# Two transformer layers with modulated norms: who issues the store and the read back of three pairs of modulation rows

**Profile.** How to read it: one execution, slowest core, us unless ns; L and a number is a source line. 1 busy time by engine, 2 the same in 40 slices (tenths; PEclk the granted TensorE clock), 3 DMA queues, 4 the chain that set the end, 5 groups by cost and what they waited for, 6 DMA issues and landing times. The chain is left out here.

```text
span 227.9 us, 3839 instructions; the slowest of 8 cores (220.0 to 227.9 us)
## 1 busy us (share of the span) xinstructions
PE 200.5 (88%) x1430; PEld 134.5 (59%) x1430; DVE 121.0 (53%) x343; ACT 92.9 (41%) x177; POOL 80.6 (35%) x110
## 2 busy tenths in 40 slices
PE   4988987999984997999899789989989899899994
PEld 4755663544431465887597677655655555557781
DVE  1612479746480068878781367555675440127642
ACT  4813474556715122110122532567646368711110
POOL 6700032000899335600230000415999910123500
PEclk9999999799996799999999958999999999999999
DMA  6997895933893540055027600019000020000002
GB/s 161 260 295 268 245 318 174 294 103 95 267 184 104 148 179 0 0 179 192 0 70 189 251 0 0 3 24 298 3 1 3 0 93 4 0 3 0 0 0 92
DMA packets 13907, 25.64 MB, mean 113 GB/s; under 512 B 2029, under 2 KB 5121, under 8 KB 13890
## 3 DMA queue, kind: packets, MB, share of 16 engines
q1 hardware_dynamic: 13602, 25.40, 36.7%
q10 hardware_dynamic: 288, 0.01, 0.1%
HBM read 24.34 MB, written 0.54 MB: 109 GB/s over the span
## 5 line engine op out<-in xcount | busy, mean ns | idle before, releaser
L771 ACT ACTIVATE PR<-K 128x512 f32<-128x512 f32 (+2 forms) x48 | 24.3, 526 | 14.5 <-PE K L1504 14.2
L899 DVE TENSOR_REDUCE mpad<-X 128x1 f32<-128x512 f32 x32 | 20.9, 686 | 10.8 <-PE X L1181 10.8
L1481 PE MATMUL X<-KS,QS 96*128 96x512 f32 (+1 forms) x64 | 22.0, 405 | 5.0 <-DVE mpad L1027 4.2
L685 ACT ACTIVATE PR<-K 128x512 f32<-128x512 f32 x32 | 18.2, 596 | 9.7 <-PE K L1199 9.4
L1027 DVE CUSTOM_DVE_ANT_0 war<-X,maskq 128x384 f32<-128x384 f32 (+3 forms) x32 | 15.0, 488 | 12.7 <-PE X L1481 12.6
L1199 PE MATMUL K<-QS,KS 128*128 128x512 f32 x32 | 15.8, 509 | 5.7 <-ACT PR L685 3.9
L1502 PE MATMUL K<-QS,KS 128*128 128x512 f32 (+2 forms) x48 | 18.8, 415 | 0.0
L1027 DVE CUSTOM_DVE_ANT_0 wqk<-X,maskq 128x512 f32<-128x512 f32 (+3 forms) x32 | 15.0, 489 | 6.4 <-PE X L1481 6.2
L1481 PEld LDWEIGHTS X<-KS,QS 96*128 96x128 f32 x64 | 11.8, 211 | 8.8 <-DVE mpad L1027 7.6
L481 POOL TENSOR_TENSOR vareps<-mv,epscol 128x1 f32<-128x1 f32 x14 | 2.7, 190 | 38.1 <-DVE mv L806 38.1
L1181 PE MATMUL X<-KS,QS 96*128 96x512 f32 x32 | 13.8, 453 | 0.8 <-DVE mpad L899 0.7
(11 more groups left out here) (285 smaller groups left out, 443.9 us busy)
## 6 DMA issues: line engine op xcount, KB each, us to landing
wmod<-in_wmod SPq DMA_DIRECT2D x10, 1024.0 KB, 11.2
wmod<-in_wmod SPq DMA_DIRECT2D x4, 512.0 KB, 8.6
wmod<-mod_rows SPq DMA_DIRECT2D x3, 512.0 KB, 3.7
x<-in_x SPq DMA_DIRECT2D x4, 256.0 KB, 4.2
wbase<-in_wbase SPq DMA_DIRECT2D x1, 1024.0 KB, 14.5
gate<-mod_rows SPq DMA_DIRECT2D x2, 512.0 KB, 5.5
wq<-in_wq SPq DMA_DIRECT2D x1, 1024.0 KB, 10.0
wo<-in_wo SPq DMA_DIRECT2D x4, 256.0 KB, 11.4
```

Source lines behind the costliest of these rows:

```text
L685: act.activation(pr_slots[:, u % PR_SLOTS, :], bank(f"e0.{u}")[:, :], ACT.Exp).then_inc(drain(f"e0.{u}"), 1)
L771: act.activation(PR[:, kh % 2, o:o + w], bank(f"e1.{u}")[:, 0:w], ACT.Exp, scale=HD1 ** -0.5)\
L899: dve.tensor_reduce(maxima_of(s % 2, 0)[:, qt, k:k + 1], bank(job)[:, :], AX.X, ALU.max).then_inc(drain(job), 1)
L1481: mm = pe.matmul(bank(job)[:, o:o + w], QS[0:STACK, g, pr, tq, :], KS[0:STACK, 2 * g + k, 0:w], start=True, stop=True)
```

**Timings so far.**

| | before |
|---|---|
| median of 3 runs | 232.3 us (232.1 to 242.55) |
| the profiled execution | 230.05 us |
| its span (core 6, the slowest; the cores 220.0 to 227.9) | 227.9 us |
| TensorE matmul busy | 200.5 us (88%) |
| VectorE busy | 121.0 us (53%) |
| ScalarE busy | 92.9 us (41%) |
| GpSimd busy | 80.6 us (35%) |
| sync queue (q1) | 13602 packets, 25.40 MB, 36.7% of 16 engines' span |
| ScalarE's queue (q10) | 288 packets, 0.01 MB, 0.1% |

**Task.**

```python
def reference(...):                       # cut to its frame
    x = L0_attn_x
    mod = (_silu(L0_c) @ L0_wmod).reshape(L0_c.shape[0], 6, 1, -1)
    sa, ca, ga, sb, cb, gb = (mod[:, 0], ..., mod[:, 5])
    ga = (2 * (ga >= 0) - 1) * jnp.maximum(jnp.abs(ga), 0.25)
    gb = (2 * (gb >= 0) - 1) * jnp.maximum(jnp.abs(gb), 0.25)
    h = _layernorm(x, axis=-1) * (1 + ca) + sa
    x = x + ga * _L0_attn_ref(h, ...)     # softmax over all 512 tokens
    h = _layernorm(x, axis=-1) * (1 + cb) + sb
    x = x + gb * _L0_ffn_ref(h, ...)      # dense + 8 low-rank experts by a router
    mod = (_silu(L1_c) @ L1_wmod).reshape(L1_c.shape[0], 6, 1, -1)
    ...                                   # the same six rows for layer 1
    x = x + ga * _L1_attn_ref(h, ...)     # causal, grouped heads
    h = _layernorm(x, axis=-1) * (1 + cb) + sb
    x = x + gb * _L1_ffn_ref(h, ...)
    return x
```

**Change tried.** Store and read back become two functions that take the engine. ScalarE issues the three stores after the exponentials of units 4, 10 and 26, and the three read backs after those of units 7, 13 and 29; it waits there for the store itself. The sync queue keeps pairs 4 and 5.

```diff
--- before.py
+++ after.py
@@ -73,6 +73,8 @@
 
 BETWEEN0 = [ (3, "mx", 1), (6, "mx", 2), (9, "ms", 2),
             (14, "mx", 3), (22, "mx", 4), (23, "pk", 0), (25, "ms", 3),]
+ROWS_OUT0 = {4: 1, 10: 2, 26: 3}
+ROWS_TO_ALL0 = {7: 1, 13: 2, 29: 3}
 UNITS1 = KV * len(KM1)
 
 BETWEEN1 = [(0, "q", 2), (1, "mx", 0, 1), (1, "q", 3), (4, "sk", 1, 2), (5, "sq", 2, 0), (6, "sq", 2, 1),
@@ -352,6 +354,24 @@
 
             return [slice(0, D // 2), slice(D // 2, D)] if u == UT - 1 else [slice(0, D)]
 
+        def rows_out(eng, n):
+
+            if n in GATE_PAIRS:
+                eng.wait_ge(s_gate, n // 3 + 1)
+            else:
+                drained(eng, f"ms{n}")
+            eng.dma_start(t_rows[n - 1].rearrange("(j m) -> j m", j=4), modraw[n][0:P:STRIP, :]).then_inc(ld[f"put{n}"], 16)
+
+        def rows_to_all(eng, n):
+
+            eng.wait_ge(ld[f"put{n}"], 16)
+            if n in GATE_PAIRS and n // 3:
+                eng.wait_ge(s_wog, 1)
+                eng.wait_ge(s_bg, 1)
+            dst = gate[:, :, :].rearrange("p a n -> p (a n)") if n in GATE_PAIRS else wmod[:, n % 2, 0, :]
+            eng.dma_start(dst, t_rows[n - 1].rearrange("(a n) -> a n", a=1).to_broadcast([P, 2 * D]))\
+                .then_inc(ld["gate" if n in GATE_PAIRS else f"rows{n}"], 16)
+
         block = ctx.enter_context(nc.Block())
 
         @block.sync
@@ -377,21 +397,6 @@
                     sp.dma_start(wmod[:, n % 2, h, :], chunks(t[f"wmod{layer}"])[:, h, kinds[0] * D:(kinds[1] + 1) * D])\
                         .then_inc(ld_mod[n % 2], 16)
 
-            def rows_to_all(n):
-
-                layer = n // 3
-                if n in GATE_PAIRS:
-                    sp.wait_ge(s_gate, layer + 1)
-                else:
-                    drained(sp, f"ms{n}")
-                sp.dma_start(t_rows[n - 1].rearrange("(j m) -> j m", j=4), modraw[n][0:P:STRIP, :]).then_inc(ld[f"put{n}"], 16)
-                sp.wait_ge(ld[f"put{n}"], 16)
-                if n in GATE_PAIRS and layer:
-                    sp.wait_ge(s_wog, 1)
-                    sp.wait_ge(s_bg, 1)
-                dst = gate[:, :, :].rearrange("p a n -> p (a n)") if n in GATE_PAIRS else wmod[:, n % 2, 0, :]
-                sp.dma_start(dst, t_rows[n - 1].rearrange("(a n) -> a n", a=1).to_broadcast([P, 2 * D]))\
-                    .then_inc(ld["gate" if n in GATE_PAIRS else f"rows{n}"], 16)
 
             for q in range(TT):
                 sp.dma_start(x[:, q, :], t["x"][q * P:(q + 1) * P, :]).then_inc(ld[f"x{q}"], 16)
@@ -418,7 +423,6 @@
             sp.dma_start(maskq[:, N - P:N], t["maskq"]).then_inc(ld["consts"], 16)
             sp.dma_start(maskk_f[:, :], t["maskk"]).then_inc(ld["consts"], 16)
             load_pair(3)
-            rows_to_all(1)
             sp.dma_start(wk1[:, :, :], chunks(t["wk1"])).then_inc(ld["kvq1"], 16)
             sp.dma_start(wq1[:, :, :], chunks(t["wq1"])).then_inc(ld["kvq1"], 16)
             sp.dma_start(wv1[:, :, :], chunks(t["wv1"])).then_inc(ld["kvq1"], 16)
@@ -426,8 +430,6 @@
                 sp.dma_start(wo1[r * STRIP:(r + 1) * STRIP, :, :], t["wo1"][r * P:(r + 1) * P, :].rearrange("(g n) m -> n g m", n=STRIP))\
                     .then_inc(ld["wo1"], 16)
 
-            rows_to_all(2)
-            rows_to_all(3)
             sp.wait_ge(s_wlo, CH)
             sp.dma_start(wbase[:, :, :], chunks(t["wW1"])).then_inc(ld["w1"], 16)
             sp.wait_ge(s_bg, 1)
@@ -440,12 +442,14 @@
             for odd in range(2):
                 sp.dma_start(xq[odd * OWN:(odd + 1) * OWN, :, :], x[0:OWN, odd::2, :]).then_inc(ld["xq"], 16)
             load_pair(5)
-            rows_to_all(4)
+            rows_out(sp, 4)
+            rows_to_all(sp, 4)
             filled(sp, "q1.1")
             sp.dma_start(wQK[:, :, :], chunks(t["wQK1"])).then_inc(ld["wqk1"], 16)
             filled(sp, "k1")
             sp.dma_start(wA1[:, :, :], chunks(t["wA1"])).then_inc(ld["a1"], 16)
-            rows_to_all(5)
+            rows_out(sp, 5)
+            rows_to_all(sp, 5)
             for u in range(UT):
                 parts = column_parts(u)
                 for i, part in enumerate(parts):
@@ -684,6 +688,10 @@
                 filled(act, f"e0.{u}")
                 act.activation(pr_slots[:, u % PR_SLOTS, :], bank(f"e0.{u}")[:, :], ACT.Exp).then_inc(drain(f"e0.{u}"), 1)
                 between(BETWEEN0, u, {"ms": mod_rows, "mx": maxima0, "pk": lambda g: None})
+                if u in ROWS_OUT0:
+                    rows_out(act, ROWS_OUT0[u])
+                if u in ROWS_TO_ALL0:
+                    rows_to_all(act, ROWS_TO_ALL0[u])
                 if u == 20:
                     raw_values("pv0.0", 0)
             raw_values("pv0.1", 1)
```

**After the run.** The edit cost 2.4% of the run time.

| | before | changed |
|---|---|---|
| median | 232.2 us | 237.35 us |
| lowest and highest run | 230.54, 242.55 us | 236.32, 238.6 us |
| ratio of the times, 95% interval | | 1.0242 [1.0171, 1.0314] |
| the profiled execution | 230.05 us | 236.32 us |
| span of its slowest core | 227.9 us (core 6) | 234.2 us (core 7) |

By the ratio the kernel became slower by 2.4%, between 1.7 and 3.1. Some executions show a lower granted clock on one or both dies and take longer (the 242.55 us above is one): ratios, and means over cores, leave them out.

A forecast was written before the change was run, and what follows sets the result against it. The prediction took layer 0's attention as bound by TensorE, busy nearly throughout and fed through score banks that ScalarE empties, with ScalarE setting the pace near the loop's end. Sum: 232.3 - 6.0 + 1.5 = 227.8 us, range 224.8 to 232.4 us.

The forecast's parts named there:

- The removed wait: Layer 0's attention: pair 2's store no longer queues behind layer 1 weights, giving back 3.9 + 2.1 = 6.0 us.
- 2.1 us of clock: Behind TensorE's gap, 72 to 78 us, granted clock 0.58: full clock saves 2.5 us, of which 2.1 counted.
- The waits put at 1.5 us together with the issues: ScalarE in layer 0's attention: six DMA issues mostly hidden, two store waits of some tenths each; 1.5 us taken off.
- its way to end slower: ScalarE's stores share transfer engines with pair 3's 2 MB: about 8 us at unit 7, 238 us; slower over 2%: 0.07.
- The freed sync queue: Sync queue: layer 1 weights start earlier, claimed to be off the path; no time counted.
- The gate rows some microseconds earlier: Gate rows arrive some microseconds earlier, as the first read back no longer starts at 51.95 us; off the path.

**Why the prediction was wrong.**

**The main cause.** ScalarE issued each of the three 4 KB stores itself and three units later waited for it to land, in the middle of the loop that feeds TensorE. On the slowest core they landed 11.2, 7.3 and 5.7 us after their issue, beside the sync queue's weights (busy share of the transfer engines 0.86, 0.96 and 0.71 meanwhile). ScalarE stood for 14.8 us there and TensorE for 10.0 us behind it, where the slowest core of the kernel before had 6.26 and 3.88 us. The attention ended 5.4 us later and the kernel took 237.35 us instead of 232.2. Two runs show the cause. With nothing changed on ScalarE and only the sync queue's weights held until each store had landed, the mean wait of the cores fell from 11.1 to 3.8 us and the time came back to a ratio of 1.0035 to the kernel before, whose own mean wait was 4.9 us. With the same traffic and the three read backs moved to where their stores had long landed, ScalarE waited for none and the attention ended 10.6 us earlier. Within one execution of the changed kernel it is the same: the core that waited 5.0 us in all ended its attention at 80.2 us, the one that waited 14.0 us at 86.3. The granted clock belongs to the price of a wait: it fell to 0.55 and 0.61 behind TensorE's first two gaps, and from 34 to 90 us its mean over the cores was 0.91, against 0.95 before.

**The removed wait: right in kind.** The prediction said that pair 2's store, queued behind layer 1's weights, cost TensorE a 3.9 us gap and 2.1 us of clock, 6.0 us together. The change did remove that wait. Moving pair 2's store ahead of those weights on the sync queue, with ScalarE left alone, gave 0.9819 of the time [0.9744, 0.9894], about 4.2 us, so 6.0 was somewhat too much for the kernel's time. The clock did come back: from 50 to 90 us all eight cores were granted 1.00 in that run, where the kernel before had 0.91 on the four cores with the longest gaps. Cores gained very unequally. Their wait in the kernel before ran from 1.4 to 7.4 us. The attention of core 6, from which the 6.0 us were read, ended 6.9 us earlier (80.15 to 73.28) and that of core 0 8.0 us (80.17 to 72.21), but that of core 3 only 2.75 us (79.96 to 77.21), with a granted clock of 0.65 from 38 to 46 us, where nothing waited for a store. The time is that of the slowest core, which was now core 3, so it gets less than the core from which the 6.0 us were read.

**The waits put at 1.5 us together with the issues: the step that failed.** The prediction took 2.66 us for a store, from one that had little more than a single 512 KB transfer ahead of it (busy share 0.61 meanwhile), and 3.5 us from a load on ScalarE's queue near the start, and set these against 2.5 to 3 us between issue and read back. Both came from moments that were not those in which the stores would go out. It priced the waits for pairs 2 and 3 only; the wait at unit 7 for pair 1's store, 7.13 us on the slowest core and the longest of the three there, had no price in the sum. What the 1.5 us should have been can be estimated from two ratios to the kernel before: 1.0242 with the change, and 0.9819 with the old wait removed and ScalarE left alone. They are 4.2% apart, about 10 us. The mean ends of the attention in the two are 9.4 us apart.

The row that matched was in sight: the first store of the kernel before took 13.0 us, from 38.95 to 51.95. The prediction used it only for its way to end slower, about 8 us of wait at unit 7, some more at unit 13 and 238 us, and gave any end slower by over 2% a chance of 0.07. That way is what happened (waits of 7.13 and 4.39 us, and 237.35 us in all); only the third wait, 3.29 us, is missing in it. The store on ScalarE's queue took 11.2 us at the same place, and within 3.5 us with the traffic away. The Trainium skill, in "DMA: Bandwidth & Descriptors", "Issuing engines are not separate DMA queues", says that DMAs started by different engines "ultimately run on the same 16 DMA engines and interleave with each other". The two store times, 13.0 and 11.2 us, agree with sharing.

The packets in the traces show where the time goes. The store is four packets of 1 KB, each moved in 0.05 to 0.15 us, and its landing is that of the last. On core 7 of the changed kernel three of pair 1's packets moved at 45.15 to 45.82 us and the fourth only at 50.53, 0.65 us ahead of the read back; with the traffic held away all four moved 1.2 us after the issue. In the kernel before the first store's last packet moved at 51.34 us, 4.6 us behind the third. For the 3.4 us ahead of it 4 KB packets of weights ran one behind another, 22 of them, never two side by side, while the mean share of the transfer engines was already near nothing:

```profile
48.00:50.00 2.00, 2.00 (x26) 0.72 (x19) 0.46 (x1) 1.05 (x2) 0.00 (x0) 1.00 0.06 27
50.00:52.00 2.00, 2.00 (x17) 1.13 (x14) 1.22 (x5) 1.09 (x2) 0.00 (x0) 1.00 0.04 17
```

One sixteenth is 0.06, so this looks like a single engine of the 16 that still had a backlog. Which engine a packet is on the traces don't say.

**The freed sync queue: taken as harmless, and it wasn't.** The prediction said that the earlier weights are off the path. No instruction waited for them, but they were the traffic: in the kernel before the transfer engines were nearly idle from 46 to 54 us (mean share 0.18), and in the changed kernel they were at 0.90 there, with the first store's end and the second store's start inside. The wait that the sync queue used to do, where it cost nothing, had also kept the engines free.

**The gate rows some microseconds earlier: no.** They reached GpSimd at 60.0 us on the slowest core, 57.8 before. It didn't cost anything there, but it was near: with the read back of pair 1 moved to a later unit the rows came at 62.9 us on that run's slowest core, the attention ended at about 72, and VectorE, in the norm behind it, stood 6.9 us for GpSimd.

**What to carry to other kernels.**

An engine's queue is a bad place for a wait on a DMA if the engine feeds the critical loop: leave as much distance between issue and wait as the same transfer needs under the traffic of that moment, or leave the wait to a queue that can stand. The time of a small store is read from a store with as much in flight ahead of it, not from any store that looks alike. A mean busy share near nothing doesn't say that a transfer in flight is about to land. Before a queue is freed, ask what it will send earlier and what that collides with. Where one long wait sits behind bulk loads, moving the small transfer ahead of them on the same queue (4.2 us gained here) is the smaller change.

**What the runs showed of the hardware.**

- A 4 KB store to DRAM took 1.6 us with the transfer engines' share at 0.01, within 3.5 us at 0.00, 2.7 us at 0.61, 6.5 us at 0.64, 5.7 us at 0.71, 5.0 us at 0.78, 7.3 us at 0.96 and 11.2 us at 0.86, so the share alone doesn't give the time. The last of its four packets does, and it moved up to 5.5 us behind the third.
- With much in flight the sync queue stands at an issue too: in the changed kernel the issue of `wv1` took 8.59 us, where in the kernel before it took 0.51.
- The same program has very different waits on the eight cores: in the kernel before, for the same store, 1.4 us on core 1 and 7.4 us on core 3, with spans of 220.0 and 227.2 us.
- The granted clock was 0.58 behind the 3.88 us gap of TensorE in the kernel before (72 to 78 us), and in the changed kernel 0.55 behind its gap of 3.28 us (52.2 to 56 us), 0.61 behind that of 3.84 us (62 to 66 us) and 1.00 behind that of 2.84 us (81.4 to 87 us). In windows of 2 us its lowest is 0.50, the lower of the two levels, 1.2 of 2.4 GHz. It also fell to 0.65 in a stretch without such a gap (38 to 46 us on core 3 of the kernel before with pair 2's store moved ahead of the weights).
